# A gated delta-rule block: one half's substitution moved from VectorE to GpSimd, with the second slice's preparation in a new order

### What is the reference?

```
h = layernorm(x) * (1 + ca) + sa                       # x: 16 x 256 x 128
q, k = silu(h @ Wq), silu(h @ Wk);  k = k / |k|        # 16 heads of 8
v, beta, a = h @ Wv, 2 * sigmoid(h @ Wbet), sigmoid(h @ Wf)
for t in range(256):                                   # for each sequence and head, S is 8 x 8
    S = a[t] * S
    u = v[t] - k[t] @ S
    S = S + beta[t] * outer(k[t], u)
    o[t] = q[t] @ S
x = x + ga * ((o / rms(o) * norm_w) @ Wo)
h = layernorm(x) * (1 + cb) + sb
x = x + gb * max_prob * expert_ffn(h)                  # top 1 of 8 experts, silu(a) * g @ w2
```

### Which lines change?

- GpSimd: both halves' key pairs and weighted keys after group 0 (before: half 0 after group 0, half 1 after group 2); half 1's substitution of the second slice after group 3 (before: VectorE, from chunk 21); both halves' query products after group 4 (before: with the key pairs); both halves' query decays after group 6.
- VectorE: norms of half 1's keys after chunk 5 instead of 10; both halves' pairs after chunk 10, then half 0's substitution alone.
- TensorE: both key sums at group 1, both query sums ahead of group 5's outputs; the gate columns at group 7; the attention rows and the ranks stand behind the output sums that they stood before.
- ScalarE: query sums emptied at chunks 28 and 31 instead of 13 and 25; output sums at other chunks. The weighted columns move behind the root of the first slice's rows.
- A second buffer for the pairs of half 1, and other banks for the sums.

```diff
-    PREP = (1, 10)
-    SOLVE = (11, 20)
-    W_AT = (0, 2)
-    Q_AT = (1, 5)
-    QK_AT = (4, 6, 13, 25)
-    AT_ROWS_GA = 6
-    AT_WOG = NCH // 2 - 1
+    PREP = (1, 5)
+    SOLVE = 10
+    W_AT = 0
+    SUB_AT = 3
+    QUERIES_AT = (4, 6)
+    QK_AT = (4, 6, 28, 31)
+    AT_ROWS_GA = 7
-    OUT_AT = {0: (11, 11), 1: (15, 15), 2: (19, 19), 3: (23, 23), 4: (25, 25), 5: (27, 28), 6: (30, 31), 7: (33, 34),
-              8: (40, 41), 9: (46, 47), 10: (49, 50), 11: (53, 54), 12: (57, 58), 13: (61, 62)}
+    OUT_AT = {0: (11, 11), 1: (14, 14), 2: (17, 17), 3: (20, 20), 4: (24, 25), 5: (27, 28), 6: (30, 31), 7: (33, 34),
+              8: (38, 39), 9: (43, 44), 10: (48, 49), 11: (52, 53), 12: (56, 57), 13: (59, 60)}
...
+        def substitution(h, s, j):
+
+            X4 = slice_rows(X_[h], s).rearrange("p (n i) x -> p n i x", i=C)
+            m = C - 1 - j
+            room = QK if s and h else TMP
+            T4 = room[:, 0:SCH * m * 2 * HD].rearrange("p (n i x) -> p n i x", n=SCH, i=m)
+            col = pair_rows(h, s)[:, :, C * (j + 1) + j:C * C:C].unsqueeze(3).broadcast_to([P, SCH, m, 2 * HD])
+            return T4, col, X4[:, :, j:j + 1, :].broadcast_to([P, SCH, m, 2 * HD]), X4[:, :, j + 1:C, :]
...
@@ TensorE
-                if g - 1 == W_AT[0]:
-                    sum_keys(0)
-                    sum_queries(NHALF)
-                if g - 1 == W_AT[1]:
-                    sum_keys(1)
-                if g - 2 == W_AT[1]:
-                    sum_queries(NHALF + 1, (0, 1))
-                if g - 3 == W_AT[1]:
-                    sum_queries(NHALF + 1, (2, 3))
+                if g - 1 == W_AT:
+                    for h in range(NHALF):
+                        sum_keys(h)
+                if g - 1 == QUERIES_AT[0]:
+                    for h in range(NHALF):
+                        sum_queries(NHALF + h)
...
@@ GpSimd
-                if g in W_AT:
-                    h = W_AT.index(g)
-                    multiply_keys(h)
-                    weigh_keys(h, 1)
-                    multiply_queries(h, 1)
-                    decay_keys(h, 1)
-                if g in Q_AT:
-                    decay_queries(Q_AT.index(g), 1)
+                if g == W_AT:
+                    for h in range(NHALF):
+                        multiply_keys(h)
+                        weigh_keys(h, 1)
+                if g == SUB_AT:
+                    pool.wait_ge(sem("kk_done", 1), 1)
+                    pool.wait_ge(sem("uw_started", 1), 4)
+                    for j in range(C - 1):
+                        T4, col, row, rest = substitution(1, 1, j)
+                        link(pool.tensor_tensor(T4, col, row, ALU.mult))
+                        ins = pool.tensor_tensor(rest, rest, T4, ALU.subtract)
+                        if j < C - 2:
+                            link(ins)
+                        else:
+                            ins.then_inc(sem("prep_done", 1), 1)
+                if g == QUERIES_AT[0]:
+                    for h in range(NHALF):
+                        multiply_queries(h, 1)
+                        decay_keys(h, 1)
+                if g == QUERIES_AT[1]:
+                    for h in range(NHALF):
+                        decay_queries(h, 1)
...
@@ VectorE, second_preparation
-                yield from after_chunk(SOLVE[1])
-                for d in range(1, C):
-                    yield from key_products(1, 1, d)
-                for j in range(C - 1):
-                    yield from substitute(1, 1, j)
+                yield from after_chunk(SOLVE)
+                for h in range(NHALF):
+                    for d in range(1, C):
+                        yield from key_products(h, 1, d)
+                for j in range(C - 1):
+                    yield from substitute(0, 1, j)
```

More of the change, by code:

```diff
@@ L101, in adaln_block @@
         TMP = big[:, 6144:7680]
-        L = big[:, 7680:8192].rearrange("p (n a) -> p n a", n=SCH)
+        L = [big[:, at:at + 512].rearrange("p (n a) -> p n a", n=SCH) for at in (7680, 11776)]
         QK = big[:, 9216:12288]
@@ L348, in query_sums, with key_pairs, pair_rows @@
                 size = SCH * (C - d)
-                tiles.append(bank[7 if j == 1 else 5][:, at:at + size].rearrange("p (n i) -> p n i", n=SCH))
+                tiles.append(bank[(5, 7, 4, 5)[j]][:, at:at + size].rearrange("p (n i) -> p n i", n=SCH))
                 at += size
             return tiles
-        def key_pairs():
+        def key_pairs(h):
             tiles, at = [], 0
+            products, sums = ((TMP, bank[4]), (QK, bank[5]))[h]
             for d in range(1, C):
                 size = SCH * (C - d)
-                tiles.append((TMP[:, at * HD:(at + size) * HD].rearrange("p (n i k) -> p n i k", n=SCH, i=C - d),
-                              bank[4][:, at:at + size].rearrange("p (n i) -> p n i", n=SCH)))
+                tiles.append((products[:, at * HD:(at + size) * HD].rearrange("p (n i k) -> p n i k", n=SCH, i=C - d),
+                              sums[:, at:at + size].rearrange("p (n i) -> p n i", n=SCH)))
                 at += size
             return tiles
+        def pair_rows(h, s):
+            return L[h if s else 0]
+        def substitution(h, s, j):
[5 more added lines that the diff above has]
+            return T4, col, X4[:, :, j:j + 1, :].broadcast_to([P, SCH, m, 2 * HD]), X4[:, :, j + 1:C, :]
         def query_rows(j, d):
@@ L556, in sum_queries @@
                     else:
-                        pe.wait_ge(sem("qk_evac"), j)
+                        pe.wait_ge(sem("qk_evac"), NHALF)
+                        pe.wait_ge(sem("kk_done", j - NHALF), 1)
                 for d in distances:
@@ L567, in sum_keys @@
                 pe.wait_ge(sem("kk_ready"), h + 1)
[L568 to L572, removed]
+                pe.wait_ge(sem("qk_evac") if h else sem("proj_evac"), 1 if h else 4 * NB)
+                for t4, ps in key_pairs(h):
                     for k in range(HD):
@@ L663, in _ @@
                 for h in range(NHALF):
-                    if g == G_ATTEND:
-                        attend(0, 2 * h)
-                        attend(0, 2 * h + 1)
                     sum_outputs(g, h)
+                    if g == G_ATTEND and h == NHALF - 1:
+                        for q in range(4):
+                            attend(0, q)
+                    if g == G_TURN + 2 and h == 0:
+                        rank(0)
                     if G_TURN <= g < G_TURN + 2:
@@ L675, in _ @@
                             router(3)
-                            rank(0)
             pe.wait_ge(sem("w1_in"), 16)
@@ L809, in multiply_queries @@
                     pool.wait_ge(sem("qk_ps"), j)
+                    pool.wait_ge(sem("kk_ps"), NHALF)
+                    pool.wait_ge(sem("prep_done", 1), 2)
                 K4 = slice_rows(K_[h], s).rearrange("p (n i) d -> p n i d", i=C)
@@ L818, in multiply_keys @@
                 for hh in range(NHALF):
-                    pool.wait_ge(sem("prep_done", hh), 1 if hh == h or h == 0 else 2)
+                    pool.wait_ge(sem("prep_done", hh), 1)
+                if h == 1:
+                    pool.wait_ge(sem("qk_ps"), NHALF)
                 K4 = slice_rows(K_[h], 1).rearrange("p (n i) d -> p n i d", i=C)
-                for d, (t4, ps) in enumerate(key_pairs(), start=1):
+                for d, (t4, ps) in enumerate(key_pairs(h), start=1):
                     last = pool.tensor_tensor(t4, K4[:, :, d:C, :], K4[:, :, 0:C - d, :], ALU.mult)
@@ L1374, in key_products @@
                 beta, a, n2, rt, rn, t_, d2, d3 = slice_vectors(h, s)
-                diag = L[:, :, C * d:C * C:C + 1]
+                diag = pair_rows(h, s)[:, :, C * d:C * C:C + 1]
                 if s == 0:
@@ L1383, in key_products @@
                     dve.wait_ge(sem("kk_ps"), h + 1)
-                    sums = key_pairs()[d - 1][1]
+                    sums = key_pairs(h)[d - 1][1]
                 w = at(t_, d, C)
@@ L1399, in substitute @@
             def substitute(h, s, j):
-                X4 = slice_rows(X_[h], s).rearrange("p (n i) d -> p n i d", i=C)
+                T4, col, row, rest = substitution(h, s, j)
                 if j == 0:
                     dve.wait_ge(sem("uw_started", h), 2 * (s + 1))
[L1403 to L1408, removed]
+                yield from settle(dve.tensor_tensor(T4, col, row, ALU.mult))
+                ins = dve.tensor_tensor(rest, rest, T4, ALU.subtract)
                 if j < C - 2:
@@ L1571, in second_preparation @@
             def second_preparation():
[L1573 to L1581, removed]
-                for d in range(1, C):
[L1583 to L1588, removed]
-                    yield from substitute(0, 1, j)
-                yield from decay_factors(1, 1)
-                yield from after_chunk(SOLVE[1])
-                for d in range(1, C):
-                    yield from key_products(1, 1, d)
-                for j in range(C - 1):
-                    yield from substitute(1, 1, j)
```

(18 more changed lines are left out.)

### What does the profiler show before the change?

The page is one execution under the profiler, slowest core; times in us unless marked ns, Lnnn a source line. Parts: engine busy times, 40 slices in busy tenths (PEclk is TensorE's granted clock), DMA queues, the critical chain, the costliest instruction groups (busy, mean ns, idle before and its releaser), DMA issues.

```text
span 531.9 us, 8970 instructions
## 1 busy us (share of the span) xinstructions
PE 387.8 (73%) x2675; PEld 351.7 (66%) x2675; DVE 425.2 (80%) x1212; ACT 273.6 (51%) x591; POOL 270.9 (51%) x315
## 2 busy tenths in 40 slices
PE   2947570696967779866096876587999898999980
PEld 1312220686967779866096876576989898999980
DVE  5749988999799996999999899966795641548733
ACT  2777784836214423645466556273464464655620
POOL 1125331959999977644746928601222477232330
PEclk9987876597797688977588977798999997999995
DMA  8247769990000000940220000114311013333105
GB/s 210 54 75 101 92 98 144 108 76 1 1 0 2 0 1 2 344 132 0 42 40 1 1 1 30 52 35 71 80 37 32 32 51 99 82 81 102 53 31 163
DMA packets 50031, 33.98 MB, mean 64 GB/s; under 512 B 10960, under 2 KB 46560, under 8 KB 49984
## 3 DMA queue, kind: packets, MB, share of 16 engines
q1 hardware_dynamic: 46976, 28.01, 28.8%
q0 software_dynamic: 3008, 5.40, 3.3%
HBM read 14.21 MB, written 10.26 MB: 46 GB/s over the span
## 4 chain that ended last, share of the span: by engine, by line
DVE 40%; PE 34%; issue 8%; ACT 6%; POOL 5%; DMA 4%; SPq 1%; POOLq 0%; DVEq 0%; ACTq 0%
PE bank L702 11%; PE bank L717 6%; DVE U L1453 5%; DVE S L1466 5%; PE bank L561 5%; DVE p L1447 4%; DVE p L1460 4%; PE bank L541 4%; DVE big L1406 3%; DVE X L1408 2%; PE bank L508 2%; PE bank L545 1%; POOL placed_y L902 1%; PE bank L574 1%; DVE XN L1294 1%
## 5 line engine op out<-in xcount | busy, mean ns | idle before, releaser
L541 PE MATMUL bank<-prod_o,ID 128*128 128x128 f32 x512 | 82.4, 327 | 41.2 <-POOL prod_o L285 19.6
L541 PEld LDWEIGHTS bank<-prod_o,ID 128*128 128x128 f32 x512 | 76.9, 237 | 42.7 <-POOL prod_o L285 20.3
L902 POOL DMA_INDIRECT placed_y<-Q,place x46 | 44.1, 958 | 106.8 <-DVE Q L1670 68.3
L702 PE MATMUL bank<-Q,p 128*128 128x128 f32 x736 | 96.3, 279 | 0.0
L702 PEld LDWEIGHTS bank<-Q,p 128*128 128x128 f32 x736 | 91.3, 196 | 0.1
L1044 ACT ACTIVATE p<-S,GAM 128x64 f32<-128x64 f32 x126 | 48.4, 410 | 77.2 <-DVE S L1466 76.5
L278 POOL TENSOR_TENSOR prod_o<-Q,ST 128x1024 f32<-128x1024 f32 x28 | 62.2, 2223 | 40.9 <-PE bank L545 32.5
L1205 ACT ACTIVATE p<-big 128x1024 f32 x46 | 48.5, 1056 | 44.8 <-PE bank L702 41.6
L1466 DVE TENSOR_REDUCE S<-p 128x64 f32<-128x320 f32 x126 | 55.4, 475 | 5.0 <-ACT p L1044 5.0
L1453 DVE TENSOR_REDUCE U<-p 128x32 f32<-128x288 f32 x128 | 52.8, 441 | 0.0
L1447 DVE TENSOR_TENSOR p<-S,bank 128x256 f32<-128x256 f32 x128 | 49.3, 408 | 0.9 <-ACT bank L1039 0.9
(11 more groups left out here) (253 smaller groups left out, 801.3 us busy)
## 6 DMA issues: line engine op xcount, KB each, us to landing
big<-in_L_ffn_w_dram SPq DMA_DIRECT2D x1, 4096.0 KB, 13.5
big<-big SPq DMA_DIRECT2D x16, 192.0 KB, 5.0
Q<-sorted_h SPq DMA_DIRECT2D x46, 64.5 KB, 2.0
sorted_h<-ZERO SPq DMA_DIRECT2D x2, 1472.0 KB, 19.8
X<-in_L_attn_x_dram SPq DMA_DIRECT2D x8, 256.0 KB, 4.3
big<-big SPq DMA_DIRECT2D x16, 128.0 KB, 4.7
X<-Q SPq DMA_DIRECT2D x32, 64.0 KB, 2.4
K<-placed_y SPq DMA_DIRECT2D x8, 256.0 KB, 3.4
```

The costliest lines, as they stand in the source:

```text
L541: pe.matmul(ps, ID[:, :], prod_o[:, k % 2, i, :], start=(i == 0), stop=False, skip_group_check=True)
L702: m = pe.matmul(bank[(1, 6)[g % 2] + k][:, c * P:(c + 1) * P], W1E[g % 2][:, f:f + P], XST[:, g % 3, :], start=True, stop=True)
L902: pool.indirect_dma_start(placed_y[g // NF], bass.IndirectOffsetOnAxis(ap=place[:, g:g + 1], axis=0), YS[:, g % YR, :], None).then_inc(sem ...
```

### How fast was the old version?

| | |
|---|---|
| median of 3 runs | 533.69 us (533.29 to 533.94) |
| profiled execution | 533.69 us, span 531.9 us |
| VectorE busy | 425.2 us (80%) |
| TensorE busy | 387.8 us (73%) |
| ScalarE busy | 273.6 us (51%) |
| GpSimd busy | 270.9 us (51%) |
| VectorE busy in 230 to 290 us | 60.0 of 60 us |
| chain that ended last | VectorE 40%, TensorE 34%, issue 8%, ScalarE 6% |

### What happened to the run time?

Run time went up by 5.8%.

The changed kernel takes 566.97 us (median; 561.16 to 570.78), the kernel before 533.82 in the same comparison: a ratio of 1.058, interval [1.054, 1.063]. That is 33 us slower, where 539 was forecast and 547 was the upper bound.

The account below looks back on a forecast made before the run. VectorE's recurrence was taken to set the pace; 10.7 us less substitution alone would give about 523 us, but a stop in chunk 28, 7 to 14 us later than before, mostly reaches the end: 539 us, range 529 to 547.

Parts of the forecast that it names:

- VectorE's gain: VectorE, half 1's substitution: 10.7 us taken away, then VectorE runs ahead and stands still in chunk 28.
- the length of the row: GpSimd and TensorE, group 3's states to group 5's output sum: ends near 220 to 227 us, 7 to 14 later.
- states of group 3 kept at: ScalarE, start of the row: 161.3 us before, nearer to 166 with both halves' preparation ahead.
- wait before group 3's products: GpSimd, between group 3's kept states and its products: no wait counted, 0 us.
- substitution on GpSimd: GpSimd, half 1's substitution in the row: about 12 us, at 1.96 us for 1,024 elements.
- each of two query sums: TensorE, sum after each half's query products: 7 to 10 us, against 10.9 before to ScalarE's copy.
- group products: GpSimd, products of groups 3 and 4 in the row: 6.6 us for each group.
- query products: GpSimd, each half's query products in the row: 6.1 us per half.
- output sum: TensorE, group 5's output sum at the row's end, behind both query sums: 3 us.
- the wait for the pair sums: VectorE, both pairs solved after chunk 10: nothing new beyond some 3 us waiting for the second half's pair sums.
- what comes behind chunk 31: After the stop in chunk 28: most of the delay reaches the end; a few us may return from removed waits.

### Why the prediction had the wait right and its length wrong

**The main cause.** In the changed kernel VectorE stands still for 26.26 us in chunk 28. ScalarE, in program order, waits from 207.5 to 235.8 us to empty group 5's output sum, and while it waits it decays no states, which VectorE needs. That sum comes last in a row on two engines: products of group 3, substitution, products of group 4, half 0's query products, their sum, half 1's query products, their sum, group 5's sum. This row is about 24 of the 33 us: with only the part behind chunk 31 put back as before, the kernel took 558.75 us, against 534.58 before, and the longest wait was still 26.3 us. The other 8 or so come from behind chunk 31.

Four more runs show that it is the order of the row, and not the moved work. With the substitution back on VectorE and the new order kept, the kernel took 560.5 us; with the substitution alone moved to GpSimd and the old order kept, 537.4 us, against 534.6 before. With the query products in front of the substitution, all the work being the same, it took 550.8 us and the wait fell to 10.80 us. With the chunks at which ScalarE empties the sums moved later and nothing else, 559.9 us. The Trainium skill says of the engines' queues ("PSUM — Partial Sum Buffer", "Engine vs sequencer instructions") that those of ScalarE, VectorE and GpSimd are strict FIFO; the trace agrees, ScalarE being busy 0.04 us in those 28.3.

**Right: VectorE's gain is not kept.** The forecast was that VectorE saves 10.7 us on the substitution, runs ahead, and stops in chunk 28. It did: the states of group 6 were kept 5.9 us earlier than before, those of group 7 20.4 later. With the substitution alone moved, the saved 10.7 us turned into 11.3 us of additional waiting.

**Wrong: the length of the row.** This is the step that failed most. The forecast put the row's end at 220 to 227 us, 7 to 14 later than before; ScalarE emptied the sum at 235.79, 22.6 later. These terms were short:

| term | forecast, us | measured, us |
|---|---|---|
| states of group 3 kept at | 166 | 169.0 |
| wait before group 3's products | 0 | 4.05 (173.05 - 169.00) |
| substitution on GpSimd | 12 | 13.6 (179.57 to 193.14) |
| each of two query sums | 7 to 10 | 10.53 and 10.67 |

The rest (group products 6.5 twice, query products 6.0 twice, output sum 2.9) was as forecast. Even with both query sums at 10 us the forecast's row ends at 226.4 us, 9.4 short: the wait that it put at nothing is 4.05, the later start 3.0, the substitution 1.6 and the two sums together 1.2, less 0.4 in the rest. At the lower end the two sums lack 7.2 us and are the largest miss: in the kernel before 10.9 us passed from the end of such products to ScalarE's copy, and the forecast took 7 to 10 without giving a reason.

The wait before group 3's products was not seen at all: GpSimd waited for TensorE to take group 2's products, and TensorE for ScalarE to empty a sum of group 1. TensorE had the same kind of wait in the kernel before; its timelines, before and after:

```profile
162.62 3.37 PE L541 MATMUL bank<-prod_o,ID 128*128 128x128 f32 x16 [7.60 <-ACT K L1074]
```

```profile
167.66 3.76 PE L555 MATMUL bank<-prod_o,ID 128*128 128x128 f32 x16 [11.95 <-ACT K L1102]
```

In the kernel before it cost GpSimd nothing, since half 1's key and query products kept it busy until its products of group 3 began at 176.48. The change moved those products away, and the wait came to light.

**Wrong: the wait for the pair sums.** Both halves' pairs in one go were to cost a wait of some 3 us; VectorE waited 0.90 us for the first half's and 7.07 for the second's, against 3.12 in all before:

```profile
148.50 0.25 DVE L1418 TENSOR_TENSOR XN<-XN,bank 128x96 f32<-128x96 f32 x1 [7.07 <-PE bank L586]
```

These waits are one part of why the states of group 3 were kept at 169.0 instead of 161.3.

**Wrong: what comes behind chunk 31.** The forecast let a few us come back there, and put no cost on the new order. Instead the kernel lost 13.6 us more between the states of groups 7 and 15, 131.4 us against 117.8. With the late output sums, the attention rows, the ranks and the gate columns put back, this stretch took 121.9 us and the kernel 558.75: the part of the change that the forecast took for harmless costs some 6 to 8 us (8.2 by the medians, 1.1% by the ratios). The gate columns are not the reason for the largest wait there; which of the other pieces does it was not parted.

### What carries over to other kernels?

Follow each moved item to its first consumer in another engine's program order, and compare the time at which that consumer reaches it with the end of the whole row in front, shared buffers included: here a sum wanted at 207.5 us ended at 235.8. Work taken from the busiest engine is worth nothing as long as the next engine in the row is as late; moved alone it left the time within 1%. When such a row is summed up, use the durations that the trace has for each step, not shorter ones, and ask which waits were hidden behind the work that is moved away.

### What did the runs show of the hardware?

In these traces an elementwise VectorE operation with both inputs in SBUF and a GpSimd operation stop one another for whole instructions. In the changed kernel the largest subtraction of half 0's substitution took 3.43 us; half 1's, which in the kernel before began ahead of the next GpSimd operation, took 1.75. Timelines of VectorE and of GpSimd, after:

```profile
151.44 1.74 DVE L1431 TENSOR_TENSOR big<-big,X 128x1536 f32<-128x1536 f32 x1
...
153.44 3.43 DVE L1432 TENSOR_TENSOR X<-X,big 128x1536 f32<-128x1536 f32 x1
```

```profile
153.12 2.14 POOL L278 TENSOR_TENSOR prod_o<-Q,ST 128x1024 f32<-128x1024 f32 x1 [7.70 <-PE bank L559]
155.21 3.69 POOL L285 TENSOR_TENSOR prod_o<-PD,U 128x128 f32<-128x128 f32 x4
```

GpSimd's product began first, and VectorE ended 1.6 us after it, about its own length; then GpSimd's next four, 1.20 us elsewhere, took 3.69, of which the first took 1.94 and ended 0.3 us after VectorE's subtraction. The Trainium skill states that a VectorE instruction with two SBUF inputs contends with a GpSimd instruction that reads SBUF, for ports that are an exclusive lock ("SBUF — State Buffer", "Who interferes with whom"); this trace agrees. The recurrence, whose operations read PSUM or have one input, did not slow beside GpSimd's substitution: with that alone moved, a pair of `next_state` took 0.86 us at 187.41, in the midst of it, as elsewhere.

TensorE's key sums follow its clock, which the query sums hardly do. The view by windows of TensorE (window, length, busy, granted clock, DMA share, GB/s): before, one half's key sums; after, both halves':

```profile
131.20:137.80 6.60, 6.60 (x50) 1.00 0.01 2
```

```profile
131.80:148.20 16.40, 16.40 (x97) 0.71 0.00 1
```

At the full granted clock, 2.4 GHz, one half took 6.65 us; in a stretch that had 0.71 of it on average, two took 16.67, 8.3 each. In the run with only the part behind chunk 31 put back the same two took 13.81, at 0.87 in that stretch. Each of the query sums took 10.5 to 10.9 us at 0.71, 0.76 or 0.84, and 10.4 at 1.00 in the run with the query products first. The difference in the key sums lies in VectorE's wait for the second half's, 7.07 us in the changed kernel and 4.2 with the part behind chunk 31 put back, and so in the row that follows: there ScalarE emptied group 5's sum at 230.76 instead of 235.79.
